# A cross-attention layer whose side work changes place in its software pipeline

**Trace summary.** One profiled execution on the slowest core, in us unless ns is written; L12 is line 12 of the kernel. 1 busy time (PEld: TensorE's weight loads), 2 busy tenths in 40 slices (PEclk: granted clock), 3 DMA queues, 4 the chain that ended last, 5 costly groups with the idle time before them and its releaser, 6 DMA issues. The chain is left out here.

```text
span 1928.8 us, 25831 instructions
## 1 busy us (share of the span) xinstructions
PE 1512.8 (78%) x9612; PEld 886.4 (46%) x9612; DVE 987.2 (51%) x1610; ACT 781.1 (40%) x996; POOL 374.2 (19%) x312
## 2 busy tenths in 40 slices
PE   2578888888736999995889999999999974466544
PEld 2444444443435888884443544534445331222222
DVE  1455554545262443543445555454564525888873
ACT  0044443335402343331234434334343344677763
POOL 0100000100013242211220211112111001655553
PEclk8589898998857999998989999999999997778777
DMA  6123333330314454432200101001010022000000
GB/s 210 35 63 60 70 75 75 76 65 24 113 50 156 164 202 168 150 117 100 101 16 19 35 1 36 13 22 36 1 35 3 2 70 89 11 11 11 14 19 22
DMA packets 43682, 122.37 MB, mean 63 GB/s; under 512 B 6848, under 2 KB 11712, under 8 KB 39616
## 3 DMA queue, kind: packets, MB, share of 16 engines
q1 hardware_dynamic: 36240, 101.67, 17.3%
q0 software_dynamic: 5760, 18.88, 3.1%
q10 hardware_dynamic: 1584, 0.46, 0.1%
HBM read 81.28 MB, written 23.07 MB: 54 GB/s over the span
## 5 line engine op out<-in xcount | busy, mean ns | idle before, releaser
L507 DVE TENSOR_REDUCE w_neg_max<-ps 128x2 f32<-128x512 f32 x256 | 173.2, 689 | 115.8 <-PE ps L699 114.0
L985 DVE TENSOR_REDUCE c_neg_max<-ps 128x4 f32<-128x1024 f32 x128 | 155.9, 1224 | 84.2 <-PE ps L1119 83.7
L607 ACT ACTIVATE w_probs<-ps 128x512 f32<-128x512 f32 (+1 forms) x256 | 131.9, 543 | 157.6 <-PE ps L719 157.6
L1057 ACT ACTIVATE c_probs<-ps 128x1024 f32<-128x1024 f32 x128 | 124.0, 1033 | 51.2 <-PE ps L1137 50.9
L2062 PE MATMUL ps<-f_w,f_xqT 128*128 128x512 bf16 x256 | 88.1, 520 | 29.8 <-DVE f_h L1937 20.8
L695 PE MATMUL ps<-w_kT,w_qT 99*64 99x256 bf16 x1024 | 106.9, 290 | 5.7 <-DVE w_neg_max L507 4.4
L716 PE MATMUL ps<-w_qT,w_kT 102*128 102x512 bf16 (+1 forms) x256 | 91.3, 359 | 14.6 <-DVE w_neg_max L507 10.5
L699 PE MATMUL ps<-w_mask_q,identb 128*128 128x512 bf16 x256 | 101.7, 397 | 0.0
L719 PE MATMUL ps<-w_mask_k,identb 128*128 128x512 bf16 (+1 forms) x256 | 90.8, 357 | 0.0
L1119 PE MATMUL ps<-c_kT,c_qT 48*128 48x256 f32 x512 | 66.5, 350 | 25.8 <-DVE c_neg_max L985 22.3
L1119 PEld LDWEIGHTS ps<-c_kT,c_qT 48*128 48x128 f32 x512 | 45.0, 213 | 81.9 <-issue 32.2
(11 more groups left out here) (286 smaller groups left out, 3267.4 us busy)
## 6 DMA issues: line engine op xcount, KB each, us to landing
m_wgu<-in_m_wgu SPq DMA_DIRECT2D x8, 1408.0 KB, 6.0
y_d<-m_y SPq DMA_DIRECT2D x8, 1280.0 KB, 6.2
c_qT<-c_q_hi SPq DMA_DIRECT2D x64, 128.0 KB, 4.6
c_w_raw<-in_f_w SPq DMA_DIRECT2D x8, 1024.0 KB, 4.8
m_w_raw<-in_f_w SPq DMA_DIRECT2D x8, 1024.0 KB, 6.1
m_wd<-in_m_wd SPq DMA_DIRECT2D x8, 768.0 KB, 6.8
c_ctxT<-in_ctxT SPq DMA_DIRECT2D x8, 512.0 KB, 3.7
c_qT<-c_q_lo SPq DMA_DIRECT2D x32, 128.0 KB, 4.9
```

The lines of the kernel that those rows point to most:

```text
L507: nc.vector.tensor_reduce(neg_max[:, t, h:h + 2], bank(*j).rearrange("p (h k) -> p h k", h=2), AX.X, ALU.max, negate=True).then_inc(done[j ...
L607: nc.scalar.activation(weights(n), src, ACT.Exp).then_inc(done[jobs.slot(j)], 1)
L985: nc.vector.tensor_reduce(neg_max[:, t, :, 2 * ip:2 * ip + 2, gi], banks(*j).rearrange("p r (i k) -> p r i k", i=2), AX.X, ALU.max, negate ...
L1057: nc.scalar.activation(probs[:, n % RING, :, :], banks(*j), ACT.Exp).then_inc(done[jobs.slot(j)], 1)
```

**Timings so far.**

| what | us |
|---|---|
| median of three runs | 1929.73 |
| profiled execution, its span | 1930.57, 1928.8 |
| last DVE operation of the first attention ends | about 512 |
| one full round (from 204.7 to 259.7) | 55.0 |
| busy in the window 150 to 205: PE, DVE, ACT | 45.40, 29.99, 23.51 |
| granted TensorE clock there, and over the whole span | 0.93, 0.887 |
| norm of a batch on DVE: two statistics, two aggregates and a sum, two scalings | 1.27, about 0.5, 0.99 |
| rest of x (12 of 16 tiles): issued at, time to landing | 33.10, 14.0 |
| maxima: first reduction begins at | 56.57 |
| projection (L1172) and one query product (L1091), at full clock | about 7, 3.7 |

**Reference program.**

```python
# x, ctx: (8, 256, 512); 32 heads of 16, keys and values in 8 groups
q  = layernorm(x) @ Wq.T            # per batch 256 x 512
kh = ctx @ Wk.T;  vh = ctx @ Wv.T   # 256 x 128 each, repeated for 4 heads of a group
attn = softmax(q k^T / 4)           # 32 heads, 256 x 256
out = (attn @ v) @ Wfc.T + bfc
x = x + tanh(g_xattn[0]) * out
# then a mixture of experts, a windowed attention, and a feed-forward whose
# ternary weights are scaled by mean(|w|)
```

**Modification.** The order of the steps in a round is new. The three steps of the norm stand in the first part. The second part is `kv`, `p1`, `otr`, `p1`, `otr`, `p1`, `q` 0, two `p1`, `otr2`, `xn`, and behind it stand `mtr`, `wsum`, `fc`, `stats` and `q` 1. The transposed x has two buffers, as `xn` for batch b+3 now comes ahead of `q` 1 for batch b+2. VectorE waits, before it writes the normed x, until the transposes of the batch before are done. The scaled bias is made in the norm of batch 2 rather than of batch 0.

```diff
--- before.py
+++ after.py
@@ -775,7 +775,7 @@
     ve = sb("c_ve", [P, BT])
     rstd = sb("c_rstd", [P, BT])
     xn = sb("c_xn", [P, BT, DM])
-    xnT = sb("c_xnT", [P, KT, SEQ])
+    xnT = [sb(f"c_xnT{i}", [P, KT, SEQ]) for i in range(2)]
     q_hi, q_lo = (sb("c_q_" + n, [P, PAIRS_G, SEQ], F32R) for n in ("hi", "lo"))
     k_hi, k_lo = (sb("c_k_" + n, [P, SEQ], F32R) for n in ("hi", "lo"))
     v_tok = [sb(f"c_v_tok{i}", [P, BT, GROUPS, SLOT]) for i in range(2)]
@@ -816,12 +816,11 @@
                 out.append(("pv", (n - LAG) // 2, 0))
         return out
 
-    maxima = steps("p1", range(UNITS), 1)
-    fill = steps("kv", [0], 2) + steps("otr", range(BT), 0) + steps("norm", [0], 3) + steps("q", [0], 2) \
-        + steps("norm", [1], 3) + steps("otr2", [0], 0) + steps("q", [1], 2) + steps("norm", [2], 3)
-    order = merge(units(range(UNITS)) + steps("pv", [UNITS // 2 - 1], 0), maxima[:11], steps("wload", [0], 0)) \
-        + merge(fill, maxima[11:]) + steps("mtr", [0], 1) + steps("fc", [0], 0) \
-        + steps("xn", [0], 3) + steps("wsum", [0], 0) + steps("stats", [0], 0)
+    maxima, outs = steps("p1", range(UNITS), 1), steps("otr", range(BT), 0)
+    order = merge(units(range(UNITS)) + steps("pv", [UNITS // 2 - 1], 0), maxima[:11], steps("wload", [0], 0), steps("norm", range(3), 3)) \
+        + steps("kv", [0], 2) + maxima[11:12] + outs[:1] + maxima[12:13] + outs[1:] + maxima[13:14] + steps("q", [0], 2) \
+        + maxima[14:] + steps("otr2", [0], 0) + steps("xn", [0], 3) + steps("mtr", [0], 1) + steps("wsum", [0], 0) \
+        + steps("fc", [0], 0) + steps("stats", [0], 0) + steps("q", [1], 2)
     jobs = Jobs(SLOTS, ("xn", "q", "kv", "p1", "mtr", "s", "otr", "otr2", "fc"), order, BATCH, [0] * SLOTS)
     work.count[0:SLOTS] = jobs.total()
 
@@ -915,7 +914,7 @@
                 if (what, n) == ("norm", 1):
                     pool.wait_ge(ve_done, b + 1)
                     nc.gpsimd.tensor_tensor(rstd[:, :], ve[:, :], neg_half[:, 0:BT], ALU.pow).then_inc(rstd_done, 1)
-                    if isinstance(b, int) and b == 0:
+                    if isinstance(b, int) and b == 2:
                         pool.wait_ge(loaded, 32)
                         nc.gpsimd.tensor_tensor(gbias[:, :], bias[:, :], gate.to_broadcast([P, DM]), ALU.mult).then_inc(biased, 1)
                         pool.wait_ge(biased, 1)
@@ -959,6 +958,9 @@
                     nc.vector.tensor_scalar(ve[:, :], mv[:, :, 1], EPS, None, ALU.add).then_inc(ve_done, 1)
                 if (what, n) == ("norm", 2):
                     dve.wait_ge(rstd_done, b + 1)
+                    if not (isinstance(b, int) and b == 0):
+                        j = ("xn", 0)
+                        dve.wait_ge(full[jobs.slot(j)], jobs.before(b - 1, j) + 1)
                     for t in range(BT):
                         nc.vector.tensor_scalar(xn[:, t, :], x[:, bass.ds(b * BT + t, 1), :], mv[:, t, 0:1],
                                                 rstd[:, t:t + 1], ALU.subtract, ALU.mult).then_inc(normed, 1)
@@ -1026,7 +1028,7 @@
                 if what == "xn":
                     j = ("xn", n)
                     act.wait_ge(full[jobs.slot(j)], jobs.before(b, j) + 1)
-                    nc.scalar.activation(xnT[:, :, :].rearrange("p k (t q) -> p t k q", t=BT),
+                    nc.scalar.activation(xnT[par][:, :, :].rearrange("p k (t q) -> p t k q", t=BT),
                                          banks(*j).rearrange("p t (k q) -> p t k q", k=KT), ACT.Copy).then_inc(done[jobs.slot(j)], 1)
                 if what == "q":
                     j = ("q", n)
@@ -1089,7 +1091,7 @@
                     for e in range(2):
                         for k in range(KT):
                             op = nc.tensor.matmul(banks("q", n)[:, 0, e * SEQ:e * SEQ + SEQ], wq[:, k, 2 * n + e, :],
-                                                  xnT[:, k, :], start=(k == 0), stop=(k == KT - 1))
+                                                  xnT[par][:, k, :], start=(k == 0), stop=(k == KT - 1))
                     op.then_inc(full[jobs.slot(("q", n))], 1)
                 if what == "kv":
                     if isinstance(b, int) and b == 0:
```

**After the run.** Change in run time: -2.4%.

| | before | after |
|---|---|---|
| median, us | 1929.53 (4 runs) | 1881.42 (4 runs, 1880.19 to 1883.7) |
| ratio, 95% interval | | 0.9755 (0.9737 to 0.9772) |
| profiled span, us | 1928.8 | 1880.2 |
| first score product of round 0 starts at | 107.91 | 89.54 |
| residual of the last batch (round 7) starts at | 509.24 | 462.28 |

The kernel became 48.1 us faster. The residual of the last batch starts 46.96 us earlier, so all but 1.6 us of the difference of the spans (48.6) arises in the first attention in this profile: 18.37 us before round 0, 28.59 us in the rounds. A second profile of the same kernel, shown with the last experiment, has 18.1 us before round 0, 22.6 us in the rounds and 7.4 us behind them, where both kernels do the same work, so how the gain splits is known only to about 6 us.

What follows compares the result with a forecast made beforehand. TensorE, busy 45.40 of 55 us a round, was held by waits for VectorE or ScalarE and half clock behind them. Net 4.5 us in six rounds (27), start 9, spread 5: 41 us, less a little, 1890 us, range 1874 to 1907.

Steps and rivals of the forecast that it cites:

- Start: Before round 0: moving the bias two batches on ends TensorE's 26.68 us idle; VectorE's wait for x leaves about 9 us.
- the maxima's spread before round 0: In the round before the first exponentials, a query product fills the wait for the maxima's spread: about 5 us.
- Head of a round: First score products: waits for the residual (0.63 us) and for exponentials behind the weight sum (2.07 us) go, about 2.6 us.
- Clock: Just behind the head of a round, granted clock 0.52 for 6 us: an estimated 1.5 us of slow clock goes.
- Norms in the first part: First part of a round: norm operations, about 3.5 us of VectorE, meet three bank pairs with little slack: about 1.5 us back.
- End of a round: Transpose of the maxima waits 2.42 us for the last maximum; transposes between and query product behind the projection: 2 us less.
- The slower side: Norms stall the bank pairs' ring, slow clock only moves, start stays bound by loads: about 1942 us, chance 0.04.

Runs made afterwards that it cites:

- the last experiment: Kernel before with the scaled bias in batch 2's norm and the weight sum ahead of the output projection: 1886.19 us; beside it the full change unaltered: 1882.8 us.

**Why the prediction was right, and which of its terms were not.**

**Main cause.** Before round 0 it is the scaled bias: GpSimd waited for the output weights ahead of the reciprocal root that the norm needed, and TensorE stood idle 26.68 us; round 0 starts 18.4 us earlier with the full change. The full change was profiled twice. In the rounds, 28.6 us shorter in the first profile and 22.6 in the second, TensorE waits 11.7 to 12.9 us less, and its products take 9.7 to 16.9 us less at a higher granted clock. The idle time went in the second parts of the rounds (35.9 us before, 22.4 after), and both halves of the new order are needed for it: with the second query product put back ahead of the transpose of the maxima these parts had 44.0 us of idle time and the rounds were as long as before (399.8 us against 401.3), and with the norms put back they had 34.2 us and the rounds took 395.2 us.

**A much smaller edit reaches nearly the same time.** In the kernel before, with only the scaled bias made two batches later and the weight sum put ahead of the projection, the kernel took 1886.2 us against 1927.2 before and 1882.8 for the full change: 41.0 of 44.4 us, 92%. The bias alone gave 21.5 us and the weight sum alone 17.8. The 3.4 us between them and the full change are not clear of the runs. But this kernel wins its rounds in the first parts (18.7 of 19.9 us), the full change mostly in the second ones (18.0 of 28.6 us, and 21.5 of 22.6 in its second profile). What the early weight sum is worth within the new order, no run shows.

**Forecast and time.** 1890 us was forecast, 1874 to 1907 as the range; 1881.4 was measured, 48 us less than before where 40 was forecast. 14 us in the start and 27 in the rounds were forecast; 18.4 and 28.6 came (18.1 and 22.6 in the second profile). That the rounds agree so well is in part luck: their sum was about 18 us of waits and 9 us of clock, and it came out as 11.7 and 16.9 (12.9 and 9.7 in the second profile). Of the 8 us by which the gain exceeded the forecast, about 4 lie in the start.

**Start: right, too small.** The step was that the second reciprocal root stood on GpSimd behind a wait for the output weights and kept TensorE idle 26.68 us. Moving the bias alone brought round 0 forward by 26.1 us. That VectorE would then wait for the rest of x was right as well: it did, 11.26 us, to 49.55 us where 47 was forecast. The wait for the maxima's spread before round 0 fell from 6.16 to 0.33 us (2.02 in the second profile), where 5 us were forecast. With the norms put back into the second part round 0 starts at 76.35 instead of 89.54 us, so their place in the first part costs 13.2 us of the start.

**Head of a round: the waits went, most of the idle time stayed.** The step was that the residual held TensorE 0.63 us and the weight sum of 1.90 us held it 2.07 us through the exponentials, and that 2.6 us a round would go. Both waits went, and the one for the residual went for good, 5.0 us over six rounds. But behind it the first parts of the rounds had 30.1 us of idle time instead of 28.2 (28.9 in the second profile), because waits for VectorE, of 1.11 and 0.86 us at the head of a round, took the place of the 2.07 us. They come with the second query product behind the projection: with it put back the first parts had 19.0 us. So of this term, about 16 us in the sum, only 3 to 4 us came as idle time. In the order of the kernel before the step held: the weight sum moved alone took 7.3 us of idle time out of the first parts and shortened the rounds by 20.1 us.

**Clock: the right direction, the size not settled.** 1.5 us of slow clock in a round were forecast, 9 us in all. In the rounds the same products took 320.3 instead of 337.2 us at a granted clock of 0.96 instead of 0.91: 16.9 us, nearly twice the term; a second profile of the same kernel had 0.93 and 9.7 us, about the term. With the weight sum moved alone it was 13.6 us of 20.1. The kernel before lost the clock just behind the stalled head of a round (0.52 for 6 us, a stretch at the lower of its two levels, 1.2 GHz, for nearly all of it). With the weight sum moved alone the clock of the first parts rose from 0.86 to 0.92 in four rounds and reached 1.00 in two. The Trainium skill, "TensorE: Matmul & The Clock Gate", section "What's actually happening", has the clock follow how busy TensorE has been of late. With the weight sum moved alone the trace agrees, as idle time ahead of the stretch went and its clock rose; with the full change it can't be read so simply, as in its second profile the wait of 2.07 us is gone and the clock of the first parts is 0.86 in rounds 1 to 4 as before. What sets off the dips that remain, such as the 0.68 over a query product in three rounds of the first profile, no run here isolates.

**Norms in the first part: this term failed.** They were to cost 1.5 us in each of six rounds, 9 us of the sum, because three bank pairs leave little slack and the norm is 3.5 us of VectorE's time. The norm's operations listed above add up to 2.8 us, and in the first parts it costs nothing: at the same clock of 0.93 they took 22.80 us with norms and 22.78 with the norms put back, and at full clock 21.44 with (round 0) and 21.34 without (round 5). VectorE has the room (16.5 us busy of 22.8). Put back into the second part the norms made the kernel slower, 1891.2 us, since there the scaling of x met GpSimd's bias add and took 2.77 instead of 0.99 us. So the new place of the norms was a gain in the rounds and a cost in the start, where they wait for the rest of x.

**End of a round: right, somewhat too large.** 2 us less idle time in each of six rounds were forecast, 12 us. The second parts had 13.5 us less, but 5.0 of them are the waits for the residual, which stand at their very end, so 8.5 us are left; the wait of 2.42 us for the last maximum is gone. The shorter second part shows in full where the clocks are equal: 28.50 against 30.63 us at 0.94, and in the second profile 26.80 against 29.33 at 1.00. That the query product belongs behind the projection was right too: put back, each of six rounds began with a wait of 3.6 to 3.8 us for the maxima.

**The slower side.** It needed the norms to stall, the dips only to move and the start to stay bound by loads. The first and the last did not happen. Some dips did move, into the first query product in three rounds, and in the second profile those of the first parts stayed, without undoing the gain.

**What to carry to other kernels.**

When every engine follows one list of steps, look for side work whose own wait has nothing to do with what stands behind it: a bias that waited for weights held a reciprocal root and cost 26 us once, and a sum of 1.9 us in front of exponentials cost 18 us over the kernel. Moving those two items is two small edits and gave 92% of what the whole reordering gave. Sum the idle time of a whole stage before and after, and not only the waits that a change was made for: here the waits of 2.6 us at the head of a round went but most of the idle time stayed, as other waits took their place. Count the queue of the DMA-issuing engine as such a list too: with six transfers put ahead of four urgent ones these were issued 2.9 us later in a round.

**What the runs showed of the hardware.**

- VectorE's scaling of x (two instructions of 128x512 f32) took 0.99 us alone (0.54 us for one instruction) and 2.77 us when it started 0.17 us behind GpSimd's bias add of 2.67 us, and the pair ended at nearly the same time (166.32 and 166.59). The Trainium skill, "SBUF — State Buffer", section "Who interferes with whom", says that a `tensor_scalar` in a two-port mode and a GpSimd instruction exclude each other for the whole instruction. This trace agrees in that VectorE's instructions took 1.37 to 1.49 us each in all five rounds where the two met, against 0.54, while GpSimd's stayed near 1.3; in which mode the scaling ran, the trace does not show.
- The idle time removed can be worth less than the clock that comes with it: with the weight sum moved alone, 6.5 us of idle time went and the same products took 13.6 us less. It is no fixed ratio: the two profiles of the full change had 11.7 and 16.9 us, and 12.9 and 9.7 us.
- SyncE took about 0.6 us to issue each of these transfers (1.24 for two, 0.59 for one), and 3.7 us for the six of a query product (196.90 to 200.64). With the second query product put back ahead of the maxima's transpose, the maxima were issued 5.34 us behind that transpose instead of 2.40.
- Two profiles of the same kernel had granted clocks of 0.96 and 0.93 over the same products, 320.3 and 327.5 us of them, with 52.4 and 51.2 us of idle time, while their spans were 1880.2 and 1880.6: the rest of the kernel took 1417.9 and 1412.1 us.
